# Expert choice split into three steps and spread over the token period of a gated attention and expert kernel

## The edit

`choose` becomes `pick(b, 0)`, `pick(b, 1)` and `tally(b)`. In odd turns the first pick stands behind `logits_T` and the second behind the last `maxima`; only `tally` stays at the end. In even turns `positions` goes from behind `attention_hi` to behind `up(4)`, the first `one_hots` from ahead of the maxima to behind `logits_T`, the first `place` product from behind `up(4)` to behind `up(7)`, and its VectorE half, now `table_add`, to the end. The `place_added` wait goes from the maxima to the attention product that writes the same bank.

```diff
 def second_period(do, b):
...
     do("logits_T", b)
+    do("pick", b, 0)
     up(6)
...
     nxt("maxima", 3)
+    do("pick", b, 1)
     up(7)
...
-    do("choose", b)
+    do("tally", b)
...
 def period(do, b):
...
     if odd:
         do("place", f.prev(), 1)
+        do("table_add", f.prev(), 1)
     else:
         do("count", f)
     do("attention_hi", b)
+    up(1)
     if not odd:
         do("counted", f)
-        do("positions", f)
-    up(1)
...
     down(1)
-    if not odd:
-        do("one_hots", f, 0)
     nxt("maxima", 0)
     up(3)
     do("transpose_z", b)
     up(4)
     if not odd:
-        do("place", f, 0)
+        do("positions", f)
     down(2)
     do("logits", b)
     up(5)
     do("logits_T", b)
+    if odd:
+        do("pick", b, 0)
+    else:
+        do("one_hots", f, 0)
     down(3)
     nxt("maxima", 1)
     up(6)
     nxt("maxima", 2)
     down(4)
     nxt("maxima", 3)
+    if b.at(NB - 2):
+        do("pick", b, 0)
+    if odd or b.at(NB - 2):
+        do("pick", b, 1)
     down(5)
     nxt("maxima_T")
     nxt("stack_maxima")
     up(7)
+    if not odd:
+        do("place", f, 0)
     down(6)
     do("last_hidden", f)
     nxt("first_scores")
     if not odd:
+        do("table_add", f, 0)
         do("one_hots", f, 1)
     if odd or b.at(NB - 2):
-        do("choose", b)
+        do("tally", b)
...
         def pick(b, c):
...
+            if c == 0:
+                if b.at(1):
+                    dve.wait_ge(sig["r_const"], 8)
+                dve.wait_ge(sig["lg_done"], b.n + 1)
+                dve.wait_ge(sig["r_counts"], g.n)
+                dve.wait_ge(sig["counts_read"], g.n)
+            else:
+                do(dve.scalar_tensor_tensor(out=fl(lg), in0=fl(r_oh[:, 0, tiles]), scalar=-3e38,
+                                            in1=fl(lg), op0=ALU.mult, op1=ALU.add))
+            do(dve.tensor_reduce(r_m[:, c, tiles], lg, AX.X, ALU.max))
+            do(dve.tensor_tensor(tmp, lg, bc(r_m[:, c, tiles]), ALU.is_equal))
+            do(dve.tensor_tensor(tmp, tmp, em8, ALU.mult))
+            do(dve.tensor_reduce(r_i[:, c, tiles], tmp, AX.X, ALU.min))
+            do(dve.tensor_tensor(r_oh[:, c, tiles], em8, bc(r_i[:, c, tiles]), ALU.is_equal))
+            if c == 1:
+                dve.wait_ge(sig["rexp_done"], g.n)
+                st.did(dve.tensor_tensor(r_d[:, tiles], r_m[:, 1, tiles], r_m[:, 0, tiles], ALU.subtract))
...
         def maxima(b, t):
...
-                    if b.c == 1:
-                        pe.wait_ge(sig["place_added"], b.n - 1)
...
         def pv(b, p):
...
+            elif p == 2 and b.c == 1:
+                pe.wait_ge(sig["place_added"], b.n - 1)
```

More of the change, by code:

```diff
@@ L352, in last_period @@
     do("place", b, 0)
+    do("table_add", b, 0)
     do("table")
@@ L1355, in shared_out, with choose_steps, pick @@
                    .then_inc(sig["acc_done"], 1)
-        def choose(b):
+        def choose_steps(g, done):
+            first = g.n * NCHOOSE if g.pair else NPAIRS * NCHOOSE + (g.n - NPAIRS) * (NPICK + TT)
+            return Steps(dve, sig["choose_step"], first + done)
+        def pick(b, c):
             g = Group(b)
             tiles, nt = g.tiles, g.nt
-            st = Steps(dve, sig["choose_step"], g.n * NCHOOSE if g.pair else NPAIRS * NCHOOSE + (g.n - NPAIRS) * (NPICK + TT))
+            st = choose_steps(g, 5 * c)
             def do(ins):
@@ L1370, in choose @@
             lg, tmp = r_lg[:, tiles], r_tmp[:, tiles]
-            if b.at(1):
-                dve.wait_ge(sig["r_const"], 8)
-            dve.wait_ge(sig["lg_done"], b.n + 1)
-            dve.wait_ge(sig["r_counts"], g.n)
[L1375 to L1385, removed]
@@ L1386, in choose @@
-            st.did(dve.tensor_tensor(r_d[:, tiles], r_m[:, 1, tiles], r_m[:, 0, tiles], ALU.subtract))
+            if c == 0:
[7 more added lines that the diff above has]
+                                            in1=fl(lg), op0=ALU.mult, op1=ALU.add))
@@ L1387, in choose, with tally, do @@
+        def tally(b):
+            g = Group(b)
+            st = choose_steps(g, NPICK)
+            def do(ins):
+                st.did(ins)
+                st.wait()
+            dve.wait_ge(sig["r_counts"], g.n)
             if g.t0 == 0:
                 do(dve.tensor_copy(r_cum[:, :, 0], r_cum[:, :, TP]))
-            for t in range(g.t0, g.t0 + nt - 1):
+            last = g.t0 + g.nt - 1
+            for t in range(g.t0, last):
                 do(dve.tensor_tensor(r_cum[:, :, t + 1], r_cum[:, :, t], r_oh[:, :, t], ALU.add))
-            assert st.k == NPICK + nt - (g.t0 > 0)
@@ L1392, in choose @@
-            t = g.t0 + nt - 1
-            dve.tensor_tensor(r_cum[:, :, t + 1], r_cum[:, :, t], r_oh[:, :, t], ALU.add).then_inc(sig["r_onehots"], 1)
+            assert st.k == g.nt - (g.t0 > 0)
+            dve.tensor_tensor(r_cum[:, :, last + 1], r_cum[:, :, last], r_oh[:, :, last], ALU.add).then_inc(sig["r_onehots"], 1)
         def counted(b):
@@ L1446, in one_hots, with table_add @@
                .then_inc(sig["oh_row"], 1)
-        def place(b, c):
+        def table_add(b, c):
             g = Group(b)
@@ L1510, in _ @@
                            "maxima": maxima, "up": up, "last_hidden": last_hidden, "shared_out": shared_out,
-                           "hidden": hidden_lo, "choose": choose, "counted": counted,
-                           "positions": positions, "one_hots": one_hots, "place": place, "table": table, "first_tokens": first_tokens})
+                           "hidden": hidden_lo, "pick": pick, "tally": tally, "counted": counted,
+                           "positions": positions, "one_hots": one_hots, "table_add": table_add, "table": table, "first_tokens": first_tokens})
         def index_now(e):
```

## The computation

```
h = _layernorm(x, ln_g, ln_b).reshape(Tn, D)
logits = h @ Wr
top_vals, top_idx = jax.lax.top_k(logits, TOP_K)          # TOP_K = 2
gates = jax.nn.softmax(top_vals, axis=-1)
idx = top_idx.T.reshape(-1)
onehot = jax.nn.one_hot(idx, E_ROUTED, dtype=jnp.int32)
pos = jnp.sum(jnp.cumsum(onehot, axis=0) * onehot, axis=-1) - 1
keep = pos < CAPACITY
...
xe = jnp.zeros((E_ROUTED, CAPACITY, D), h.dtype).at[idx, pos_c].set(h[tok], mode='drop')
...
shared = jax.nn.silu(h @ W1s) * (h @ W3s) @ W2s
```

## The kernel as it stood

| what | us |
|---|---|
| median of three runs | 896.01 (895.62 to 900.38) |
| profiled execution, its time | 895.07 |
| profiled execution, its span | 893.3 |
| TensorE busy | 832.9 (93%) |
| VectorE busy | 587.8 (66%) |
| VectorE, both picks of `choose`, 244.52 to 247.53 | 3.0 |
| VectorE, counts of `choose`, 247.53 to 249.37 | 1.8 |
| VectorE, `positions` in turn 4, 263.94 to 267.02 | 3.1 |
| VectorE, `one_hots` (L1443 and L1445, mean) | 0.50 and 1.17 |
| stretch 243 to 273, TensorE busy of 30 us | 25.47 |
| stretch 273 to 300, TensorE busy of 27 us | 26.77 |

### Its profile

One profiled execution on the slowest core, in us unless ns is written; L12 is line 12 of the kernel. 1 busy time (PEld: TensorE's weight loads), 2 busy tenths in 40 slices (PEclk: granted clock), 3 DMA queues, 4 the chain that ended last, 5 costly groups with the idle time before them and its releaser, 6 DMA issues.

```text
span 893.3 us, 14663 instructions
## 1 busy us (share of the span) xinstructions
PE 832.9 (93%) x5262; PEld 725.7 (81%) x5262; DVE 587.8 (66%) x1284; ACT 387.7 (43%) x717; POOL 329.8 (37%) x251
## 2 busy tenths in 40 slices
PE   8788999999989999999998999999999999999990
PEld 7464876858857778588587899999999999999990
DVE  4576769777588686795777577565666757565340
ACT  4336345363353442633525245453544445353330
POOL 4841203232032230230225812818466481814333
PEclk9899999999999999999899999999999999999995
DMA  6641310422204114131032422434444333431111
GB/s 222 163 111 34 94 37 25 119 48 62 71 25 117 18 37 112 36 78 31 24 118 72 139 83 62 94 106 88 83 111 91 99 61 87 100 65 20 18 19 19
DMA packets 93985, 66.94 MB, mean 75 GB/s; under 512 B 55110, under 2 KB 80892, under 8 KB 93928
## 3 DMA queue, kind: packets, MB, share of 16 engines
q1 hardware_dynamic: 40312, 55.40, 21.9%
q0 software_dynamic: 53088, 10.30, 8.4%
q10 hardware_dynamic: 528, 0.52, 0.2%
HBM read 37.38 MB, written 14.27 MB: 58 GB/s over the span
## 4 chain that ended last, share of the span: by engine, by line
PE 70%; DVE 12%; issue 6%; ACT 3%; POOL 2%; DVEq 0%; POOLq 0%; ACTq 0%
PE bank L1574 19%; PE bank L1575 18%; PE bank L1576 18%; PE bank L1802 2%; DVE row_max L1260 2%; PE bank L1803 2%; PE bank L1804 2%; PE bank L1664 2%; PE bank L1692 2%; DVE hidden L1343 1%; ACT float_data L1080 1%; DVE hidden L1278 1%; PE bank L1698 1%; PE bank L1844 1%; PE bank L1767 1%
## 5 line engine op out<-in xcount | busy, mean ns | idle before, releaser
L1574 PE MATMUL bank<-split_operands 128*128 128x366 f32 (+4 forms) x1148 | 382.0, 333 | 9.3 <-DVE float_data L1296 4.4
L1575 PE MATMUL bank<-split_operands 128*128 128x366 f32 (+4 forms) x1148 | 376.3, 328 | 0.0
L1576 PE MATMUL bank<-split_operands 128*128 128x366 f32 (+4 forms) x1148 | 376.1, 328 | 0.0
L1574 PEld LDWEIGHTS bank<-split_operands 128*128 128x128 f32 (+1 forms) x1148 | 214.5, 187 | 29.4 <-issue 8.2
L1576 PEld LDWEIGHTS bank<-split_operands 128*128 128x128 f32 (+1 forms) x1148 | 214.1, 186 | 12.1
L1575 PEld LDWEIGHTS bank<-split_operands 128*128 128x128 f32 (+1 forms) x1148 | 214.5, 187 | 9.5
L998 POOL DMA_INDIRECT out<-float_data,scatter_now x42 | 125.4, 2987 | 179.6 <-DVE float_data L1537 97.6
L1557 DVE TENSOR_TENSOR hidden<-bank,float_data 128x366 f32<-128x366 f32 x112 | 60.5, 540 | 114.1 <-PE bank L1576 114.1
L1179 ACT ACTIVATE float_data<-bank 128x366 f32<-128x366 f32 x112 | 53.5, 478 | 113.7 <-PE bank L1576 113.7
L1176 ACT CAST split_operands<-hidden 128x366 fp32r<-128x366 f32 x112 | 55.7, 497 | 68.3 <-DVE hidden L1557 68.3
L973 POOL DMA_INDIRECT float_data<-z_scratch,gather_now x42 | 72.2, 1720 | 14.8 <-issue 14.2
(11 more groups left out here) (157 smaller groups left out, 1066.8 us busy)
## 6 DMA issues: line engine op xcount, KB each, us to landing
float_data<-in_L_ffn_W SPq DMA_DIRECT2D x21, 1024.0 KB, 8.3
split_operands<-split_operands SPq DMA_DIRECT2D x96, 128.0 KB, 2.3
float_data<-in_x SPq DMA_DIRECT2D x8, 512.0 KB, 4.6
z_scratch<-float_data SPq DMA_DIRECT2D x8, 512.0 KB, 3.2
out<-float_data SPq DMA_DIRECT2D x7, 512.0 KB, 2.9
split_operands<-split_operands SPq DMA_DIRECT2D x8, 192.0 KB, 3.8
float_data<-in_L_ffn_W1s SPq DMA_DIRECT2D x2, 512.0 KB, 9.5
float_data<-in_L_ffn_W3s SPq DMA_DIRECT2D x2, 512.0 KB, 7.8
```

Source lines behind the costliest of these rows:

```text
L1574: pe.matmul(o, lhs[0], rhs[0], start=first, stop=False)
L1575: pe.matmul(o, lhs[0], rhs[1], start=False, stop=False)
L1576: return pe.matmul(o, lhs[1], rhs[0], start=False, stop=last)
```

## Timing with the edit

New time over old: 0.9838, so faster.

The changed kernel took 883.83 us (median of six runs, 880.28 to 887.64), the kernel before, beside it, 898.19 us (893.48 to 903.35). The ratio is 0.9838, interval 0.9804 to 0.9871: 1.6% faster, where 888 us and about 0.991 were forecast.

What follows compares the result with a forecast made beforehand. TensorE was taken to bound the token phase, waiting for VectorE at even turns' heads. Gains of 3.5 us (turn 4), 2 each (turns 2, 6) and 1.5 (last border), about 9, less 1 charged, gave 896 - 8 = 888 us, range 884 to 893.

Steps and rivals of the forecast that it cites:

- the sum of what comes back: Whole kernel: about 9 us gained in even turns and the last border, less 1 us charged, so 896 - 8 = 888 us.
- the charge of 1 us for the middle: Between the up groups: first pick, positions and one-hots hold up the maxima, 0.3 us a turn, 1 us in all.
- the waits and their owner: Heads of even turns: TensorE waits for VectorE's full queue, 4.4 us for projection sums and 1.9 us for transposed attention.
- the excess of an even turn over an odd one: Even turns: only this can come back of 6 us moved, 3.5 us in turn 4, 2 us each in turns 2 and 6.
- the forecast's own rule: Turns compared from one transpose of the maxima to the next, 61.63 us even against 56.75 odd; only the excess returns.
- the placing product only moves: Even turns: the placing product's 0.8 us of TensorE work changes place, with no gain counted.
- The last border: Border from turn 6 to 7: it loses 3 us of picks, which gives 1.5 us.
- The strongest way to the other side: Positions and one-hots stall TensorE 3 us in each of three even turns, 1 us in two odd: 11 us lost, 898 us.

## Looking back

### Why the prediction was right in its cause and too small in its size

**The main cause is VectorE's queue ahead of the even turns' heads.** TensorE waited there for VectorE: in turn 4 1.8 us for the projection sums, 1.2 us for the transposed attention and 0.8 us for a Silu that stood behind the copy of the attention in ScalarE's order. With 6 us of choosing and positions out of the way, the stretch from the first up product behind the attention to the first maxima, the head of the turn, fell from 19.50, 22.75 and 21.11 us in turns 2, 4 and 6 to 18.35, 18.28 and 18.36, in which TensorE doesn't wait: 8.4 us, of about 11 that the traces show gained at equal clock. With only the picks put back to the end of the turn, the three stretches grew by 4.2 us in all and the time was 892.9 us, against 883.8 for the changed kernel. With only positions, one-hots and placing product put back they grew by 2.0 us and the time was 888.1.

**The step that failed is the sum of what comes back.** It gave 8 us; the same terms measure 10.9. The placing product, put at nothing with no reason given, brought 1.5 us; the charge of 1 us for the middle was not due; the heads brought 0.9 more than forecast, the border from turn 6 to 7 0.5 less.

**Right: the waits and their owner.** The forecast took the excess of an even turn over an odd one for what can come back: 3.5 us in turn 4 and 2 in each of turns 2 and 6, 7.5 in all. Measured in the heads were 4.5, 1.2 and 2.8, 8.4 in all. That the sum is nearer than its parts is luck: turn 2 was put 0.8 too high, turns 4 and 6 were put 1.0 and 0.8 too low. In turn 4 the whole excess came back: its head took 22.75 us, that of odd turn 3 18.75 (198.03 to 216.78), with a placing product of 0.8 us where turn 4 has the counting product of 0.4 (the forecast took 0.6), so about 18.3 for equal work. For turn 2 the forecast's own rule gives almost nothing, as the turn took 56.91 us (125.46 to 182.37) against 56.75. Its border, the stretch ahead of the head, is 1.5 us shorter than that of turn 4 (14.20 against 15.67), and only a comparison stretch by stretch shows the excess of its head.

**Wrong by 1 us: the charge for the middle.** The first pick, the positions and the one-hots were to hold up the maxima in the middle of the turn (from the first maxima to their transpose), 0.3 us a turn. They cost nothing: the middle of turn 4, which got the positions and within which the one-hots moved, took 22.35 us, as did the middle of odd turn 3 before it got the picks (216.78 to 239.13); with the picks it took 22.34 (221.21 to 243.55). VectorE idles there in holes of 0.6 to 2 us; what overhangs them did not lengthen TensorE's waits (0.4 us in the middle of turn 4, before and after).

**Wrong by 1.5 us: "the placing product only moves".** Moved alone, it made the middle 0.86 us shorter and the border behind it only 0.35 longer. TensorE waited there for the exponentials of ScalarE before (0.7 us), so it had room.

**The last border, from turn 6 to 7.** 1.5 us were forecast for the picks that leave it; with the picks of turn 6 alone put back it grew by 1.0 us (17.02 against 16.03). That term was too large by 0.5.

**The rest is in part the clock.** These terms give 8.4 + 1.0 + 1.5 = 10.9 us, against 8 forecast; the medians lie 14.4 us apart. The profiled runs lie 13.9 us apart from turn 2 on, and by our estimate 2.9 of that is the half clock of the run before at the border of turns 6 and 7, which leaves 11.0. Runs of the same mean granted clock, 0.974 to 0.976, took 898.2 to 900.7 us before (six runs, mean 899.2) and 885.9 to 887.6 after (three, mean 886.9): 12.3 us apart. About 2 us of the measured median are thus the different clock of the runs that were drawn, which is chance as far as the runs show. The 1.4 us between 12.3 and 10.9 stay unexplained. Whether fewer waits also make such falls rarer stays open: with the choosing back at the end of the turn, the heads of turns 4 and 6 and that border kept their waits and ran at full clock, and so did the border with only turn 6's picks back; with the placing product alone moved the clock fell in that border as in the kernel before.

**The strongest way to the other side**, stalls of 3 us in the middle of each even turn and 1 us in each odd one, did not come: the even middles lost 0.86 us each, the odd ones kept their length.

### What to carry to other kernels

Before moving small steps of a helper engine, look for the stretch in which the main engine waits for it, and measure the excess of that stretch over its twin without them, at equal work: here that excess came back whole, and not the length of the steps. Compare stretch by stretch, since two turns can differ elsewhere. Put such steps, in pieces of the size of the helper's holes, where the main engine is full; here pieces of 1.2 to 3 us between matrix groups cost nothing. And a product of the main engine itself is cheaper where it waits for another engine anyway: moved there, 0.86 us cost 0.35.

### What the runs showed of the hardware

- A wait can be passed on by an engine that only keeps its order: ScalarE's copy waited 4.08 us for VectorE, its table load (1.28 us) and Silu came behind it, and TensorE's 0.8 us of waiting was put down to ScalarE.
- VectorE stood still for 1.4 to 1.5 us between turns 3 and 4, where its loop goes round (252.78 to 254.21 us before, 254.20 to 255.72 after), and not at the border of turns 5 and 6 in straight code (before, the last addition ran from 369.56 to 371.18 and the transpose began at 371.11). The profile names a TensorE product, but by the program that one is the first attention product, which ended at 248.96 us (before), 3.8 us ahead of the idle time; the store that the step also waits for had landed at about 227. That this is the loop's return is argued from its place, not shown by a run. It came out of the critical stretch with the change, and fits turn 4 having been the slowest head.
- TensorE's granted clock went to its half level (1.2 of 2.4 GHz) for some microseconds in other places from run to run. Once it fell right after a wait: with the placing product alone moved, TensorE waited 1.85 us for VectorE up to 272.12, and the next 3.95 us ran at 0.57. In the kernel before, a wait of 1.0 us for the exponentials up to 430.45 stood ahead of a stretch at 0.50 (432 to 438). The same waits elsewhere had no such fall behind them: in the kernel before TensorE waited 1.78 us for VectorE up to 271.06, and from 272 to 280 the clock was 1.00.
